# Causal attention with queries and keys split into two float32r parts on two 64-row tiles of TensorE, and all causal masking of the row maxima on VectorE

## The diff under test

- Queries and keys are split into two parts that the engines round to float32r, and three products of parts are kept. A head then takes 48 rows (50 with the two parts of its maximum), and the heads of a unit go two by two on two row tiles that begin at rows 0 and 64.
- In layer 0, ACT writes the high part from PSUM and one DVE instruction makes the low part; in layer 1, ACT rounds and DVE subtracts. The subtraction on POOL and two rounds on DVE are gone.
- The maximum tasks for tails of 128 and 256 columns no longer get the mask by matmuls. DVE adds it, with one `tensor_tensor_reduce` for each head, where one `tensor_reduce` took all heads of the bank. The tails of 128 columns of both halves share a bank. There are still 40 tasks in a unit.
- The maxima are turned without being negated; the rows that hold ones in the keys hold -1.0 instead. Each half's maxima are written as two parts for each row tile, four DMAs where three were.
- POOL sets the whole key buffer before the first load.

The diff, cut (of long removed pieces the first lines stand):

```diff
-PARTS = 3
 HL = 2
-Q_PART = [0, 0, 0, 1, 1, 2]
-K_PART = [0, 1, 2, 0, 1, 0]
+Q_PART = [0, 0, 1]
+K_PART = [0, 1, 0]
 TERMS = len(Q_PART)
 M_ROW = TERMS * DK
-KROWS = M_ROW + PARTS
-LOADED = 2 * TERMS * 16
+KROWS = M_ROW + HL
+ROW_TILES = 2
+PAIRS = GROUP // ROW_TILES
+ROWS = P // ROW_TILES
+LOADED = 2 * ROW_TILES * TERMS * 16
 SLOTS = 3
-MASKED = -1e30
+MASKED = -2.0 ** 100
...
+    def tasks(kind, half, q, pairs):
+        return [(kind, half, q, i, list(range(p, p + pairs))) for p in range(0, PAIRS, pairs)
+                for i in range(ROW_TILES)]
     out = []
     for half in range(QH):
-        tasks = []
+        own = [] if half else tasks("both", QH - 1, 0, PAIRS)
         for q in range(KT):
-            n = min(GROUP, KT // (q + 1))
-            tasks += [("tail", half, q, list(range(h, h + n))) for h in range(0, GROUP, n)]
+            if q:
+                own += tasks("tail", half, q, min(PAIRS, KT // (q + 1)))
             if half:
-                tasks += [("full", half, q, [h]) for h in range(GROUP)]
-        out.append(tasks)
+                own += tasks("full", half, q, 1)
+        out.append(own)
     first, second = out
     return first + second[:4] + [("turn", 0)] + second[4:] + [("turn", 1)]
-
-
...
-MC = [5, 6]
+MC = [1, 2]
...
-        qs = carve(qs_a, 0, [SLOTS, QH, GROUP, TILE], BF16)
-        ks = carve(ks_a, 0, [SLOTS, GROUP, T], BF16)
+        qs = over("qs", qs_at, [SLOTS, QH, PAIRS, TILE])
+        ks = over("ks", ks_at, [SLOTS, PAIRS, T])
...
-                        sp.dma_start(
-                            qs[DK * t:DK * (t + 1), bass.ds(slot, 1)].rearrange("p o a h q -> p (o a h) q"),
...
+                        for i in range(ROW_TILES):
+                            r = slice(ROWS * i + DK * t, ROWS * i + DK * (t + 1))
+                            sp.dma_start(
+                                qs[r, bass.ds(slot, 1)].bitcast(F32).rearrange("p o a j q -> p (o a j) q"),
+                                qd[L, Q_PART[t], bass.ds(unit, 1), i:QH * GROUP:ROW_TILES]
+                                .rearrange("o a d q -> d (o a) q")
+                            ).then_inc(s["ld"], 16)
+                            if L:
+                                sp.dma_start(ks[r, bass.ds(slot, 1), 0].bitcast(F32),
+                                             kd[L, K_PART[t], bass.ds(g * DK, DK), bass.ds(b * T, T)]
+                                             ).then_inc(s["ld"], 16)
...
-                        for part in range(PARTS):
-                            sp.dma_start(qs[M_ROW + part:M_ROW + part + 1, bass.ds(slot, 1), half]
...
+                        sp.wait_ge(s["mx_red"], uses_to_turn(unit, half))
+                        for i in range(ROW_TILES):
+                            for part in range(HL):
+                                at = ROWS * i + M_ROW + part
+                                sp.dma_start(qs[at:at + 1, bass.ds(slot, 1), half].bitcast(F32)
+                                             .rearrange("p o j q -> p (o j q)").rearrange("p (a q) -> p a q", q=P),
+                                             mpart[PAIRS * KT * i:PAIRS * KT * (i + 1), half, part, :]
+                                             ).then_inc(s[f"mr{half}"], 16)
...
-                    pe.wait_ge(s["mc"], NMC * unit + (1 if half == 0 else MC[0] + 2))
+                    if half:
+                        pe.wait_ge(s["mc"], NMC * unit + MC[0] + 1)
                     return pe.transpose(ps[0:GROUP * KT, bank, 0:P],
-                                        negm[:, half].rearrange("p h q -> p (h q)"), ident[:, :])
-                kind, half, q, heads = what
...
+                                        mraw[:, 1, half].rearrange("p i j q -> p (i j q)"), ident[:, :])
+                kind, half, q, i, pairs = what
+                n = TILE if kind == "full" else P * (q + 1)
+                r = slice(ROWS * i, ROWS * i + M_ROW)
+                parts = [(half, j) for j in pairs] if kind != "both" else [(a, j) for a in range(QH) for j in pairs]
+                for k, (a, j) in enumerate(parts):
+                    at = 0 if kind == "full" else a * TILE
+                    mm = pe.matmul(ps[:, bank, n * k:n * (k + 1)], qs[r, slot, a, j, P * q:P * (q + 1)],
+                                   ks[r, slot, 0 if L else j, at:at + n],
+                                   start=(k == 0), stop=True, skip_group_check=True)
...
-                for h in (2 * pair, 2 * pair + 1):
-                    mm = pe.matmul(ps[:, 4 + h, 0:TILE - off], ks[0:KROWS, slot, 0 if L else h, P * j:P * (j + 1)],
-                                   qs[0:KROWS, slot, half, h, off:TILE], start=True, stop=True)
+                for i in range(ROW_TILES):
+                    r = slice(ROWS * i, ROWS * i + KROWS)
+                    mm = pe.matmul(ps[:, 4 + ROW_TILES * pair + i, 0:TILE - off],
+                                   ks[r, slot, 0 if L else pair, P * j:P * (j + 1)],
+                                   qs[r, slot, half, pair, off:TILE], start=True, stop=True)
...
+                    for u in range(U):
+                        r = slice(0, rows[u])
+                        dve.wait_ge(s["q_hi"], U * n + u + 1)
+                        dve.tensor_tensor(parts[u][r, 1, :].bitcast(F32R), q[r, u, :], parts[u][r, 0, :],
+                                          ALU.subtract).then_inc(s["q_parts"], 1)
                 else:
                     for u in range(U):
                         dve.wait_ge(s["q_ev"], U * n + u + 1)
-                        if n >= 2:
-                            dve.wait_ge(s["q_out"][n % 2][u], OUT[u])
...
+                        dve.scalar_tensor_tensor(out=parts[u][:, 1, :].bitcast(F32R), in0=ps[:, 2 + u, :],
+                                                 scalar=(DK ** -0.5 if u < 2 else 1.0), in1=parts[u][:, 0, :],
+                                                 op0=ALU.mult, op1=ALU.subtract).then_inc(s["q_parts"], 1)
...
-                    dve.tensor_copy(mrow[:, what[1], 0, :], ps[0:GROUP * KT, bank, 0:P]).then_inc(s["mx_red"], 1)
+                    half = what[1]
+                    high, low, row = mpart[:, half, 0, :], mpart[:, half, 1, :], ps[0:GROUP * KT, bank, 0:P]
+                    if not (isinstance(unit, int) and unit == 0):
+                        dve.wait_ge(s[f"mr{half}"], ROW_TILES * HL * 16 * unit)
+                    dve.tensor_copy(high.bitcast(F32R), row).then_inc(s["mc"], 1)
+                    dve.wait_ge(s["mc"], NMC * unit + MC[0] * half + half + 1)
+                    dve.tensor_tensor(low.bitcast(F32R), row, high, ALU.subtract).then_inc(s["mx_red"], 1)
                 else:
-                    kind, half, q, heads = what
-                    m = P * (q + 1) if kind == "tail" else TILE
...
+                    kind, half, q, r, pairs = what
+                    if kind == "full":
+                        ins = dve.tensor_reduce(mraw[:, 0, half, r, pairs[0], q:q + 1], ps[:, bank, :], AXIS_X, ALU.max)
+                    else:
+                        m, mask = P * (q + 1), causal[:, KT - 1 - q:KT, :].rearrange("p k n -> p (k n)")
                         dve.sem_inc(tick, 1)
-                        dve.tensor_tensor_reduce(out=v, in0=v, in1=mask, scale=1.0, scalar=MASKED, op0=ALU.add, op1=ALU.max,
-                                                 accum_out=mraw[:, 1, heads[0], at:at + 1]).then_inc(s["mx_red"], 1)
...
+                        parts = [(a, j) for a in (range(QH) if kind == "both" else (half,)) for j in pairs]
+                        for k, (a, j) in enumerate(parts):
+                            v = ps[:, bank, m * k:m * (k + 1)]
+                            ins = dve.tensor_tensor_reduce(out=v, in0=v, in1=mask, scale=1.0, scalar=MASKED, op0=ALU.add,
+                                                           op1=ALU.max, accum_out=mraw[:, 1, a, r, j, q:q + 1])
+                    ins.then_inc(s["mx_red"], 1)
+                    if half and i == LAST_OF_HALF[half]:
+                        dve.wait_ge(s["mx_red"], before + n + 1)
+                        dve.tensor_tensor(mraw[:, 1, 1], mraw[:, 1, 1], mraw[:, 0, 1], ALU.max).then_inc(s["mc"], 1)
...
-                own.step(pool.memset(ks_a[96:P, 0:SLOTS * GROUP * T // 2].bitcast(BF16), 1.0))
-                def part_of_pool(u, ready, n):
...
+                pool.memset(ks[:, :, :, :].bitcast(F32), -1.0).then_inc(ones_set, 1)
...
-                    for u in range(U):
-                        rows = KV_HEADS * DK if L and u == 2 else P
...
```

More of the change, by code:

```diff
@@ L111 @@
 TURN_OF_HALF = [i for i, t in enumerate(TASKS) if t[0] == "turn"]
+assert TURN_OF_HALF[0] - max(i for i, t in enumerate(TASKS[:TURN_OF_HALF[0]]) if t[0] == "both" or t[1] == 0) > 3
 PV_LAG = 2
@@ L160, with uses_to_turn @@
 assert (NTASK - 1) % BANKS == 0
-MC = [5, 6]
+MC = [1, 2]
 NMC = sum(MC)
+def uses_to_turn(unit, half):
```

(122 more changed lines are left out.)

18 lines of the change are left out of this document (2 added, 16 removed).

## What the kernel has to compute

```python
def attention(x):                       # 2 sequences, 16 heads of 16 channels, T = 1024
    q, k, v = project(x)                # layer 1: apply_rope(q), apply_rope(k), 4 key/value heads
    logits = jnp.einsum('bhqd,bhkd->bhqk', q, k) / sqrt(16)
    logits = logits + causal_mask       # a key after the query does not count
    probs = jax.nn.softmax(logits, axis=-1)
    out = jnp.einsum('bhqk,bhkd->bhqd', probs, v)
    return out @ w_out
```

## The kernel as it stood

| what | before |
|---|---|
| time, median of 3 | 1014.17 us |
| the profiled execution: its own time, its span | 1015.96 us, 1014.2 us |
| mean granted TensorE clock | 0.934 of full speed |
| busy over the span: PE, weight loads, DVE, ACT, POOL | 88%, 46%, 77%, 46%, 32% |
| line 611, `scores`: 768 matmuls of 99 rows, bf16 | 181.1 us busy |
| line 595, maximum pass: 768 matmuls of 96 rows, bf16 | 233.2 us busy |
| line 629, `values`: 1536 matmuls, 32 columns wide, f32 | 163.2 us busy |
| line 698, float32r operands, 128 rows, 512 columns: 256 matmuls | 64.8 us busy; mean of one weight load 195 ns, against 98 ns at line 611 |
| 100 us of steady attention: L1141, L1129, L1138, L1094 (small DVE work on the maxima) | 337, 324, 216, 274 ns each, 7 of each |
| the same 100 us: L600, mask matmuls | 6.3 us busy, 54 of them |
| the same 100 us: L888 exponential of 128x1024 | 1023 ns each, 38 of them |

### One profiled run, no edit

How to read it: one execution, slowest core, us unless ns; L and a number is a source line. 1 busy time by engine, 2 the same in 40 slices (tenths; PEclk the granted TensorE clock), 3 DMA queues, 4 the chain that set the end, 5 groups by cost and what they waited for, 6 DMA issues and landing times. The chain is left out here.

```text
span 1014.2 us, 17820 instructions
## 1 busy us (share of the span) xinstructions
PE 895.1 (88%) x5079; PEld 467.4 (46%) x5084; DVE 779.1 (77%) x1868; ACT 466.2 (46%) x678; POOL 322.6 (32%) x457
## 2 busy tenths in 40 slices
PE   6995899999999987889889658999999999588895
PEld 6652233334333553546456423333433335467775
DVE  5899998988898356663648999999888984667664
ACT  0430365666666624222112303666666666365442
POOL 5145122122222103644724531211222223134355
PEclk9996699999999997899999856999999999999998
DMA  8039624544230060000001442011111000000001
GB/s 295 22 110 166 114 32 61 64 64 53 39 35 0 2 223 24 18 0 1 0 1 39 92 103 41 9 34 41 41 40 29 12 0 2 1 0 1 22 21 42
DMA packets 43592, 48.07 MB, mean 47 GB/s; under 512 B 8080, under 2 KB 37904, under 8 KB 43280
## 3 DMA queue, kind: packets, MB, share of 16 engines
q1 hardware_dynamic: 43536, 47.35, 22.3%
HBM read 34.61 MB, written 12.32 MB: 46 GB/s over the span
## 5 line engine op out<-in xcount | busy, mean ns | idle before, releaser
L888 ACT ACTIVATE shared<-ps 128x1024 f32<-128x1024 f32 (+3 forms) x384 | 297.4, 811 | 168.4 <-PE ps L611 165.8
L595 PE MATMUL ps<-ks_a,qs_a 96*128 96x512 bf16 (+3 forms) x768 | 233.2, 354 | 35.0 <-DMA qs_a<-q_parts 10.7
L1105 DVE TENSOR_REDUCE mraw<-ps 128x1 f32<-128x512 f32 (+2 forms) x352 | 227.7, 681 | 12.5 <-PE ps L595 5.5
L1418 POOL TENSOR_SCALAR_AFFINE_SELECT shared<-shared 128x256 f32<-128x256 f32 x256 | 102.5, 406 | 420.0 <-ACT shared L888 416.7
L611 PE MATMUL ps<-qs_a,ks_a 99*128 99x512 bf16 (+3 forms) x768 | 181.1, 329 | 1.3 <-ACT shared L888 0.8
L595 PEld LDWEIGHTS ps<-ks_a,qs_a 96*128 96x128 bf16 x768 | 68.9, 100 | 213.0 <-DVE mraw L1105 96.4
L629 PE MATMUL ps<-shared,vbuf 128*32 128x512 f32 (+3 forms) x1536 | 163.2, 498 | 1.3 <-POOL shared L1418 0.5
L1102 DVE CUSTOM_DVE_ANT_0 ps<-ps,causal 128x384 f32<-128x384 f32 (+1 forms) x256 | 152.4, 652 | 7.3 <-PE ps L595 5.9
L694 PE MATMUL ps<-hT,qs_a 128*128 128x512 f32 x192 | 95.2, 648 | 13.2 <-DVE shared L1288 13.1
L611 PEld LDWEIGHTS ps<-qs_a,ks_a 99*128 99x128 bf16 x768 | 64.4, 98 | 68.9 <-ACT shared L888 43.5
L698 PE MATMUL ps<-hp,gu1r 128*128 128x512 f32 x256 | 64.8, 408 | 15.7 <-DVE qs_a L1340 8.5
(11 more groups left out here) (144 smaller groups left out, 1179.8 us busy)
## 6 DMA issues: line engine op xcount, KB each, us to landing
qs_a<-q_parts SPq DMA_DIRECT2D x96, 128.0 KB, 3.8
ks_a<-k_parts SPq DMA_DIRECT2D x48, 128.0 KB, 5.7
q_parts<-shared SPq DMA_DIRECT2D x16, 192.0 KB, 3.1
q_parts<-attn_a SPq DMA_DIRECT2D x16, 192.0 KB, 3.1
xres<-in_x SPq DMA_DIRECT2D x4, 512.0 KB, 13.3
ks_a<-in_guT SPq DMA_DIRECT2D x1, 2048.0 KB, 12.0
out<-xres SPq DMA_DIRECT2D x4, 512.0 KB, 2.9
attn_a<-in_wmod SPq DMA_DIRECT2D x1, 1536.0 KB, 7.2
```

What stands on the lines that cost most here:

```text
L595: mm = pe.matmul(ps[:, bank, n * j:n * (j + 1)], qs[0:M_ROW, slot, half, h, P * q:P * (q + 1)], ks[0:M_ROW, slot, 0 if L else h, at:at + n ...
L888: act.activation(prob[:, k % RING, 2 * pair:2 * pair + 2, 0:TILE - off], ps[:, 4 + 2 * pair:6 + 2 * pair, 0:TILE - off], ACT.Exp).then_inc ...
L1105: dve.tensor_reduce(mraw[:, int(kind == "tail"), heads[0]:heads[-1] + 1, half * KT + q], ps[:, bank, 0:m * len(heads)].rearrange("p (h k) ...
L1418: pool.affine_select(out=v, in_=v, compare_op=ALU.is_ge, fill=0.0, base=0, pattern=[[0, 2], [1, P]], channel_multiplier=-1).then_inc(s["dg ...
```

## Timing with the edit

The kernel now needs 7.9% more time.

The change made the kernel slower: 1100.94 us, the median of 4 runs (1088.61 to 1111.13), against 1014.11 us; the ratio is 1.0792, with a 95% interval of 1.0731 to 1.0853. The profiled execution is the slowest of the four, 1111.13 us with a span of 1109.2 us and a mean granted clock of 0.789 (the others: 0.800 to 0.819), so its trace is used for where the time went, not for the ratio.

What follows compares the result with a forecast made beforehand. PE was taken to bound the steady attention, with DVE setting the pace after the change. 1014 us less 14 (units), 2 (last units and first maximum passes) and 18 (projections) gave 980 us, range 957 to 1002.

Steps and rivals of the forecast that it cites:

- PE should fall below DVE, which then sets the pace: Steady attention: without mask matmuls (6.3 of 100 us) and with row tiles side by side, PE needs less time than DVE.
- DVE, 28.6 us a unit: Steady attention: DVE's work goes from 27.5 to 28.6 us a unit, against a period of 30 us.
- the 14 us from its pace: Steady attention: with DVE setting the pace and some idle left, 1 us gained for each of 14 units.
- 1.8 less for small work: DVE in the attention: eight small instructions less in a unit give back 1.8 us.
- The projections, 18 us: Projections: DVE keeps one instruction, freeing 4 to 5 us a tile, part hidden; layer 0 gains 11 us, layer 1 gains 7.
- The microsecond that each longer first maximum pass was to lose: First maximum passes, bound by DVE: 1 us lost each; with 2 us gained in each last unit, 2 us gained together.
- The rival, slow weight loads: PE in attention: float32r loads of 195 ns, no row-tile overlap, 3 us more a unit, about 1042 us; slower 0.11.

## Afterwards

### Why the prediction was wrong

**The main cause.** The change cut the rows that each matmul contracts over from 96 and 99 to 48 and 50, and TensorE's granted clock fell from 1.00 (2.4 GHz) to a mean of 0.70 in both attentions, with long stretches at 0.50 (1.2 GHz) in which PE was busy the whole time. PE bounds the attention, so each of 16 units went from 30.4 to 37.6 us, 116 us in all. Two runs show it. The kernel before, in bfloat16, with the same instructions but only 48 of its 96 and 99 rows, had a mean clock of 0.57 and 0.55 in its attentions and took 1325.07 us. The changed kernel with all 128 rows in each matmul, in float32r (it leaves out the row tiles and so adds the logits of two heads), had a clock of 1.00 and took 1043.32 us, 58 us less than the changed kernel, though it had lost the matmuls side by side. Whether the clock follows the rows as such or the data in them was not separated. In the four executions of the changed kernel the time goes with the clock: 1111.13 us at a mean clock of 0.789, 1103.67 at 0.800, 1098.21 at 0.808, 1088.61 at 0.819. An estimate that goes on along the ends of that line, 22.5 us for 0.03, puts the change near 1002 us at the 0.934 of the kernel before, about a hundredth faster; it reaches almost four times as far as the four points do, and no run shows it.

**The step that failed** was "PE should fall below DVE, which then sets the pace". PE stayed the bound, busy for 97.34 of 100 us, and DVE waited for it. The prediction took PE's work in columns at the granted clock of 1.00 that the rows of before showed, and did not ask what the clock would do when every matmul occupies half the array. Fewer mask matmuls and matmuls side by side did make PE's work less: a pair of 512 columns was done in 0.34 us against 0.43 at the full clock. But at 0.50 all of PE's work takes nearly twice as long, the unchanged multiplication by the values too (1.94 us against 1.06). The Trainium skill, "TensorE: Matmul & The Clock Gate", Part 1, says that the throttle goes by how busy the engine has been of late, and names two levels, 1.2 and 2.4 GHz. The trace agrees on the two levels; but busy as the profile counts it does not decide here, since PE was busy for 5.00 of 5.00 us at 0.50.

**DVE, 28.6 us a unit, and the 14 us from its pace.** The forecast let DVE go from 27.5 to 28.6 us a unit: 2.9 us more for the masked maxima, 1.8 less for small work. The single lengths were right: masked maxima of 256 and 128 columns take 461 and 329 ns, forecast were 445 and 306. The sum was not. With DVE's masks alone on the old kernel its busy time rose from 27.3 to 28.6 us a unit, 1.3 us and not 2.9, since reading the accumulator (142 ns) is nearly all hidden behind the next instruction; with the small work gone as well it was 26.9 us (all 128 rows, full clock) and 26.5 us (the changed kernel). So DVE had less to do than forecast, and still did not set the pace: at the full clock with 128 rows PE was busy for 32.0 of 32.3 us a unit. Nor does added work on DVE stay free up to the period: with its masks alone a unit took 31.3 us, not less than 30.4, and the kernel 1033.98 us against 1017.03. Whether the changed kernel would gain any of the 14 us at the full clock is open; the estimate of 1002 us leaves nothing for it, since the stretches outside the attention alone gave 22 us.

**The projections, 18 us.** The total came near: the stretch before the first `scores` matmul became 7.1 us shorter and the one between the attentions 14.6 us, 21.7 in all. The split did not, since 11 us were forecast for layer 0 and 7 for layer 1. The microsecond that each longer first maximum pass was to lose is in these numbers.

**The rival, slow weight loads.** It had row tiles that don't overlap and loads of 195 ns, for 3 us a unit, 48 us in all, and 1042 us. The kernel with all 128 rows in float32r is nearly that case: nothing side by side, loads of 189 ns, and a unit of 32.3 us, 1.9 more than before and not 3. Its 1043.32 us are so close to 1042 by luck, as some 14 us of them lie outside the attention. In the changed kernel the row tiles did overlap, and this cost stands behind the clock. The rival was on the right side of the outcome, but had neither its main cause nor its size. No path over the clock was named, so nothing in the prediction reached 1100.94 us.

### What to carry to other kernels

Before packing short contractions into row tiles, ask what the granted clock does when each matmul occupies fewer rows, and look at the clock column first in the trace after; a PE that is busy and slow looks like a PE that has too much work. Where an operand's rows can be kept many at no cost in columns (three bfloat16 parts in 96 rows here), that may be worth more than the smaller product count. And when work moves from the bound engine to one with a tenth of its time free, expect to pay for it before that tenth is used up.

### What the runs showed of the hardware that was not expected

- With the same columns and instructions the mean clock in the attention was 1.00 with 96 and 99 rows, 0.90 with 65 and with 64 rows (layer 0), and 0.57 and 0.55 with 48, which is mostly the lower level.
- With 64 and 65 rows it stood at the lower level in the first part of each attention and stayed at the upper one once it had risen, at the same work. So the level that a stretch begins with can last: with 64 rows, PE had no matmul from 80 to 90 us, the clock fell to 0.50 and it was back at 1.00 only from 170 us on, though PE was busy for all of 120 to 160 us. The kernel before has the same pause (PE busy for 0.48 us of 80 to 90) and was back at 1.00 from 120 us on. With 48 rows the clock also reached 1.00 at 170 to 180 us, but did not hold it: 0.78 in the next 10 us and 0.50 in the 10 after, with PE busy for 9.65 and 10.00 of them.
- At the full clock a change from a matmul over 128 rows to one on a row tile of 64 lost some 0.1 us, and the change back some 0.2 us.
- Reading the accumulator shows as 142 ns after each masked maximum, but little of it is time: two masked maxima of 512 columns, 0.70 us each, began 0.74 us apart (286.38 and 287.12 us in the run with added matmuls).
